# A mixed transformer-like layer stack on one core: the state space layer's long convolution in two halves, a norm of a norm from one set of statistics, one more expert weighed on ScalarE and GpSimd, and the first loads issued in the order in which they are needed

## The chip, the cores and the metric

The kernel runs on one core of one Trainium2 chip. The metric is the device time of one execution in microseconds (us), the median of several runs. A profile is one further execution taken with the hardware profiler; its span runs from the first to the last thing recorded. Engines are named as in the profile: PE is TensorE, PEld its weight loads, DVE is VectorE, ACT is ScalarE, POOL is GpSimd, SP is SyncE, which here only issues DMAs.

## What is computed

The input x has 2048 tokens of 128 features, all float32. Six sublayers follow each other, each added to its own input. A layernorm without weights stands ahead of each.

```python
x = x + 0.5 * moe(norm(x))       # 8 experts 128x128 + bias, softmax router, top one; called moe1
x = x + ssm(norm(x))             # state space layer, below; its own input norm(x) is its residual
x = x + 0.5 * moe(norm(x))       # the same weights; called moe2
x = x + 0.5 * mlp(norm(x))       # gated, 128 -> 512 -> 512 -> 512 -> 128, ternary weights; mlp1
x = x + attention(norm(x))       # 16 heads of 8, causal, rotary
x = x + 0.5 * mlp(norm(x))       # mlp2

def ssm(r):                                   # r is already normalised ("outer" norm)
    rn = norm(r) * ln_g + ln_b                # normalised once more ("inner" norm)
    x_proj, z = split(rn @ W_in.T + b_in)
    B = x_proj @ W_B.T * mean(dt)             # 16 states
    xm[t, s] = sum over u <= t of K[s, t-u] * B[u, s]     # causal convolution over all 2048 tokens
    y = (xm @ W_C.T + D_skip * x_proj) * silu(z)
    return y @ W_out.T + b_out + r
```

## The kernel before

Tokens are cut into 16 tiles of 128 (the partition dimension) and into 4 chunks of 512 (`c` = 0 to 3, 4 tiles each). Everything stays in SBUF. There is no loop over an engine's work in the ordinary sense: a planner (`Plan`) is given all steps in an order of priority, with a cost in nanoseconds for each step on each engine (`stage_jobs`, `late_jobs`), and simulates a list schedule; an engine that falls idle takes the ready step that was asked for first. The result is one fixed list of steps per engine, and the engines run their lists strictly in order, held together by semaphores. The planner also hands out the 8 PSUM banks. A cost that is wrong, or an input that the planner takes to be there and that isn't, costs nothing in itself, but a step that must wait holds up every later step of that engine's list.

The program has stretches. The first holds moe1, the norms around the state space layer and its input projections ("front"), the parameters of the convolution, then the convolution, then the tail of the state space layer and moe2. A barrier (`phase 0`) ends it. Then come mlp1 with the preparation of the first attention chunks, a second barrier, attention with a running list of row maxima (`max`), scores (`score`) and weighted values (`value`), a third barrier, and mlp2.

The parts that the change and the prediction touch:

- **First loads.** SP issues the loads of x (4 chunks, 256 KB each), the identity, the router, the experts (`mw`, 512 KB), the ssm and attention weights and the mlp weights (`fraw`, 2.8 MB), one behind the other without a wait. ACT issues `rows` (biases and parameters broadcast to all partitions, 1.67 MB) and four small ones. PE waits for identity, router and experts before its first instruction. The planner takes all of them to be there at time 0.
- **Expert biases.** `rows` is split into three bf16 parts (`ebias`): ACT L965, DVE L1211, ACT L965, DVE L1211, ACT L965. Every expert matmul on PE waits for all three.
- **Rounding.** `round` (ACT L1052) copies the 5632 mlp weights per partition into a rounded form; 11 steps `lowpart` on POOL (L906) and DVE (L1340) then look for what the rounding lost, `reload` brings the weights in again (11.8 us of DMA), and a flag for later branches is made. Nothing needs them before mlp1.
- **moe.** For each tile, PE fills two banks: per bank one bias matmul (L1500) and the product with four experts (L1501, float32, two passes). All eight experts are summed with a gate that is 0 for seven of them: ACT weighs experts 3, 4 and 7 (L983, L985, L986), DVE experts 0, 5, 1, 6 and 2 (L1256), POOL adds the parts (`mix` L880, `sum` L886 and L889) and so into X. The buffers of the parts exist for two tiles of a chunk, and ACT waits for the sum of the tile two before.
- **Norms.** Four bn_stats (L1187), four bn_aggr and an add on DVE, a power of -0.5 on POOL (L875), four tensor_scalar on DVE (L1204). The outer norm writes `xn`, POOL adds it to X (`residual`, L893), then the inner norm takes statistics of `xn` and normalises it in place.
- **Convolution.** Within a tile by a Toeplitz matrix for each state, between tiles by a state that a scan over 16 tiles carries. `conv_in` (L1540): 16 matmuls with weights `decay`, 16 columns each (one per tile), float32, so 32 passes; ACT copies to U, DVE scans (L1321), then `conv_out` (L1549, L1550): 16 with the Toeplitz weights and 16 with `powers`, 64 passes. All of it waits for the projections of chunk 3, and the tail (`unmirror` L1558, `mixc`, `skip`, `gated`, `ssmout`) of any chunk waits for all of it.

## Time and profile before

| | |
|---|---|
| median of 3 runs | 909.01 us (905.22 to 909.78) |
| profiled execution, its own time | 909.35 us |
| its span | 907.5 us |
| PE busy | 818.8 us, 90% of the span |
| DVE busy | 649.9 us, 72% |
| ACT busy | 518.8 us, 57% |
| POOL busy | 178.1 us, 20% |

The time is the span and 1.85 us around it. PE's share is high over the whole, but busy PE is not PE at full speed: the clock granted to it changes between two levels, 1.2 and 2.4 GHz, shown as 0.50 and 1.00. So a stretch is read by its clock and by what PE waited for, not by its busy share alone.

### The profile page before, as it was taken

The numbers are of one execution on the slowest core, as the hardware profiler recorded it, in microseconds if no ns is written. First come the engines' busy times: TensorE is split into PE (matmuls) and PEld (weight loads), VectorE is DVE, ScalarE is ACT, GpSimd is POOL, SyncE is SP. The second block draws the span as 40 slices with busy tenths as digits, with TensorE's granted clock in tenths as the row PEclk, the third lists the DMA queues.
The fourth block names the chain that finished last, engine by engine and source line by source line (L and its number), as shares of the span: only waits on it lengthen the run. The fifth ranks groups of instructions, "written<-read, shape, count | busy, mean of one in ns | idle before, by whom it ended". The sixth has DMA issues, their size and how long they took to land.

```text
span 907.5 us, 14144 instructions
## 1 busy us (share of the span) xinstructions
PE 818.8 (90%) x4642; PEld 419.3 (46%) x4642; DVE 649.9 (72%) x1569; ACT 518.8 (57%) x1040; POOL 178.1 (20%) x230
## 2 busy tenths in 40 slices
PE   1598698979979999799999999999999998889998
PEld 1343495536757644334443333333333332247776
DVE  4479827887384689779899988899888881037463
ACT  2463202437656545356665676665667677748675
POOL 3356521573044113102100000000000000003030
PEclk9998559989989989879999999999999999999999
DMA  8001040010003611301300000000000000000000
GB/s 279 36 3 46 0 128 1 1 47 5 1 1 92 157 40 38 90 6 31 85 14 14 1 14 15 1 14 2 14 1 1 1 2 1 1 1 2 25 3 24
DMA packets 17173, 28.17 MB, mean 31 GB/s; under 512 B 3337, under 2 KB 14105, under 8 KB 16409
## 3 DMA queue, kind: packets, MB, share of 16 engines
q1 hardware_dynamic: 15202, 25.11, 9.6%
q10 hardware_dynamic: 864, 1.84, 0.6%
q8 instruction: 49, 0.80, 0.4%
q14 instruction: 34, 0.28, 0.1%
q0 software_dynamic: 1024, 0.13, 0.1%
HBM read 19.85 MB, written 4.21 MB: 27 GB/s over the span
## 4 chain that ended last, share of the span: by engine, by line
PE 80%; DVE 7%; issue 4%; ACT 4%; DMA 2%; SPq 2%; POOL 1%; DVEq 0%; ACTq 0%; POOLq 0%
PE psum L1594 17%; PE psum L1704 15%; PE psum L1687 14%; PE psum L1666 14%; PE psum L1501 5%; ACT prob L1142 2%; PE psum L1650 2%; PE psum L1689 1%; PE psum L1668 1%; DVE xn L1204 1%; DVE mpart L1424 1%; PE psum L1500 1%; PE psum L1483 1%; DMA fraw<-in_mlp_w 1%; DMA qs_early<-mrow 1%
## 5 line engine op out<-in xcount | busy, mean ns | idle before, releaser
L1142 ACT ACTIVATE prob<-psum 128x512 f32<-128x512 f32 (+3 forms) x640 | 301.8, 536 | 167.3 <-PE psum L1687 93.2
L1424 DVE TENSOR_REDUCE mpart<-psum 128x1 f32<-128x512 f32 (+3 forms) x640 | 348.7, 601 | 48.8 <-PE psum L1668 34.9
L1704 PE MATMUL psum<-prob,vaug 128*9 128x512 f32 (+3 forms) x1280 | 152.9, 537 | 0.2 <-DVE cu L1451 0.2
L1594 PE MATMUL psum<-hidH,fw 128*128 128x512 f32 x288 | 118.0, 410 | 4.2 <-issue 3.7
L1594 PE MATMUL psum<-hidL,fw 128*128 128x512 f32 x288 | 115.0, 399 | 0.0
L1400 DVE TENSOR_TENSOR hidL<-fg,hidH 128x512 fp32r<-128x512 f32 x64 | 45.1, 708 | 62.0 <-ACT hidH L1103 62.0
L1687 PE MATMUL psum<-qs_early,ks_early 74*128 74x512 bf16 (+3 forms) x224 | 81.4, 376 | 6.7 <-DMA qs_early<-mrow 6.2
L1666 PE MATMUL psum<-ks_early,qs_early 72*128 72x512 bf16 (+1 forms) x224 | 78.3, 373 | 3.9 <-DVE mpart L1424 1.9
L1666 PE MATMUL psum<-ks_early,qs_late 72*128 72x512 bf16 (+1 forms) x224 | 78.8, 358 | 0.1
L1687 PE MATMUL psum<-qs_late,ks_early 74*128 74x512 bf16 (+3 forms) x224 | 73.7, 358 | 2.3 <-ACT prob L1142 1.9
L1501 PE MATMUL psum<-mw,XT 128*128 128x512 f32 x128 | 69.4, 625 | 0.0
L1594 PEld LDWEIGHTS psum<-hidH,fw 128*128 128x128 f32 x288 | 54.7, 190 | 21.0 <-issue 8.2
L1101 ACT ACTIVATE fg<-psum,cols 128x512 f32<-128x512 f32 x64 | 44.0, 687 | 31.4 <-PE psum L1594 31.4
L1594 PEld LDWEIGHTS psum<-hidL,fw 128*128 128x128 f32 x288 | 54.8, 190 | 13.5 <-issue 1.0
L921 POOL TENSOR_TENSOR hidL<-fg,hidH 128x512 fp32r<-128x512 f32 x24 | 31.2, 1304 | 150.7 <-ACT hidH L1076 150.6
L1668 PE MATMUL psum<-mask_qk,identb 128*128 128x128 bf16 x256 | 56.5, 223 | 0.0
L1689 PE MATMUL psum<-mask_kq,identb 128*128 128x128 bf16 x256 | 55.0, 222 | 0.0
L875 POOL TENSOR_TENSOR rstd<-vareps,neghalf 128x4 f32<-128x4 f32 x28 | 30.3, 1085 | 96.4 <-DVE vareps L1196 96.4
L1451 DVE COPY cu<-psum 128x512 f32<-128x512 f32 x16 | 10.9, 681 | 52.6 <-PE psum L1704 52.6
L1687 PEld LDWEIGHTS psum<-qs_early,ks_early 74*128 74x128 bf16 x224 | 22.3, 100 | 51.9 <-issue 28.7
L1483 PE MATMUL psum<-ident,xn 128*128 128x128 f32 x96 | 17.1, 313 | 30.0 <-DVE xn L1204 26.2
L1704 PEld LDWEIGHTS psum<-prob,vaug 128*9 128x9 f32 x1280 | 21.8, 88 | 48.1 <-issue 26.7
(168 smaller groups left out, 1228.7 us busy)
## 6 DMA issues: line engine op xcount, KB each, us to landing
fraw<-in_mlp_w SPq DMA_DIRECT2D x1, 2816.0 KB, 10.1
fw<-fraw SPq DMA_DIRECT2D x1, 2816.0 KB, 11.8
qs_early<-part_rows SPq DMA_DIRECT2D x24, 96.0 KB
ks_early<-part_rows SPq DMA_DIRECT2D x6, 384.0 KB
qs_late<-part_rows SPq DMA_DIRECT2D x24, 96.0 KB
ks_late<-part_rows SPq DMA_DIRECT2D x6, 384.0 KB
rope<-in_rope SPq DMA_DIRECT2D x8, 256.0 KB, 3.5
rows<-in_rows ACTq DMA_DIRECT2D x1, 1668.0 KB, 7.0
```

Source lines behind the costliest of these rows:

```text
L921: e.tensor_tensor(hidL[:, 0, c % 2, ob, :], fg[:, gk, :], hidH[:, 0, c % 2, ob, :].bitcast(F32), ALU.subtract).then_inc(sem["keep_low"], 1)
L1101: e.activation(fg[:, gk, :], psum[:, b, :], ACT.Gelu, scale=col(f"h{k}_s", ob)).then_inc(read[b], 1)
L1142: e.activation(prob[:, slot, lo:CH], psum[:, b, lo:CH], ACT.Exp, scale=SCALE).then_inc(read[b], 1)
L1400: e.tensor_tensor(hidL[:, k % 2, c % 2, ob, :], fg[:, gk, :], hidH[:, k % 2, c % 2, ob, :].bitcast(F32), ALU.subtract).then_inc(sem["hid_l ...
L1424: e.tensor_reduce(mpart[:, s % 2, hh, t, k:k + 1], psum[:, b, 0:n], AX.X, ALU.max).then_inc(read[b], 1)
L1501: e.matmul(psum[:, b, :], XT[:, c, tcol(t)], mw[:, CH * h:CH * (h + 1)], start=False, stop=True).then_inc(filled[b], 1)
L1594: m = e.matmul(psum[:, b, :], wt, act, start=i == 0, stop=i == n - 1)
L1666: i = e.matmul(psum[:, b, 0:n], qs[s % QS][0:KR, hh, tcol(t)], ks[k][0:KR, h, 0:n], start=True, stop=k != c)
L1668: i = e.matmul(psum[:, b, n - P:n], identb[:], mask_qk[:], start=False, stop=True)
L1687: i = e.matmul(psum[:, b, lo:CH], ks[k // TPC][:, h, tcol(k % TPC)], qs[s % QS][:, hh, lo:CH], start=True, stop=not diag)
L1689: i = e.matmul(psum[:, b, lo:lo + P], identb[:], mask_kq[:], start=False, stop=True)
L1704: i = e.matmul(psum[32 * hh:32 * hh + DK + 1, b, lo:CH], vaug[:, k, G * g + hh, :], prob[:, slot, lo:CH], start=k == 0, stop=last, skip_gr ...
```

## The change

1. **Loads.** SP loads chunk 0 of x, the identity and the router, waits for chunk 0, then issues experts and chunk 1, waits for the experts, then chunks 2 and 3, the part of `rows` with the parameters and the ssm weights, waits for these, then everything else with the mlp weights last. ACT waits for chunk 0 before it issues its loads, and loads only the biases of `rows`. The planner gets a landing time for each.
2. **Norms.** The inner norm has no statistics of its own: from the outer variance v, DVE computes both v + eps and (1 + eps) v + eps², POOL takes both powers in one instruction (8 elements instead of 4), and DVE normalises X once, with the second. The outer result, which is now needed only for the residual, is made on POOL (four tensor_scalar and the add), and only `ssmout` waits for it.
3. **moe.** Expert 2 moves from DVE to ACT (a fourth activation per tile), and POOL gets a second add in `mix`. Both moe layers use this.
4. **Convolution in two pieces** of 8 tiles. The matmuls have 8 columns instead of 16, and each piece has its own 96 passes: `conv_in` and the new step `toeplitz` need only the two chunks' projections, `conv_out` is what follows the scan. The second scan starts from the first one's last state (a copy on DVE).
5. **Planner.** Chunks of the front start 10 priority steps apart instead of 6, the expert biases come first, and many costs are restated, among them those of `max`, `score`, `value` and `evict` in attention.

```diff
-LAG = 6
+FIRST_LAG, LAG = 10, 6
+PIECES = 2
+CPP = NC // PIECES
+JP = NT // PIECES
+LANDING = {"x0": 5, "x1": 12, "x2": 16, "x3": 17, "first": 6, "experts": 12, "rows": 11, "params": 18, "cols": 11, "ssm": 20, "mlp": 38}
...
-        self.idle_at, self.ended = {engine: 0.0 for engine in ENGINES}, {}
+        self.idle_at, self.ended = {engine: 0.0 for engine in ENGINES}, {("in", name): 1000.0 * us for name, us in LANDING.items()}
...
-              "round": lambda: [(SCA, 4900, [])],
+              "round": lambda: [(SCA, 4900, [("in", "mlp")])],
...
     if stage == "residual":
-        return [(GPS, 1300, [(DVE, ("apply", "outer", *a))])]
+        return [(GPS, 3300, [(DVE, ("apply", "inner", *a))])]
...
-        return [(PE, 30 + 0.43 * n + (70 if k == s // NG else 0), [(SPQ, ("loadq", s)), (SPQ, ("loadk", k)), *behind]),
-                (DVE, 1.05 * n + 110, [(PE, key)] + ([(DVE, ("tops", s - 2))] if s >= 2 else []), 0, [key + (0,)])]
+        return [(PE, 4 + 0.42 * n + (59 if k == s // NG else 0), [(SPQ, ("loadq", s)), (SPQ, ("loadk", k)), *behind]),
+                (DVE, 1.04 * n + 147, [(PE, key)] + ([(DVE, ("tops", s - 2))] if s >= 2 else []), 0, [key + (0,)])]
...
-                (SCA, 0.83 * n + 110, [(PE, key)] + free, 0, [key + (0,)])]
+                (SCA, 0.845 * n + 169, [(PE, key)] + free, 0, [key + (0,)])]
...
-        return [(PE, 60 + 1.95 * n, [(SCA, ("score", s, k, hh)) for hh in range(G)] + [(SCA, ("val", k // TPC)), *behind, *after])]
+        return [(PE, 55 + 1.86 * n, [(SCA, ("score", s, k, hh)) for hh in range(G)] + [(SCA, ("val", k // TPC)), *behind, *after])]
...
-    steps = norm_steps("outer", c)
-    inner = norm_steps("inner", c)
-    steps += [one("residual") + inner[0]] + inner[1:]
+    steps = norm_steps("outer", c)[:2] + [[], [("apply", ("inner", c), ())], one("residual")]
...
+def conv_steps(p):
+    return [("conv_in", (p,), (ANY,)), ("toeplitz", (p,), (ANY,)), ("scan", (p,), ()), ("conv_out", (p,), ())]
...
-    plan.wave([(LAG * c, moe_steps(0, c) + front_steps(c)) for c in range(NC)] + [(1, split_steps()), (2 * LAG, param_steps())])
-    plan.wave([(0, [[("conv_in", (), (ANY,))], [("scan", (), ())], [("conv_out", (), (ANY,))]]), (0, check_steps())])
+    plan.wave([(1, split_steps())] + [(FIRST_LAG * c, moe_steps(0, c) + front_steps(c)) for c in range(NC)] + [(2 * FIRST_LAG, param_steps())])
+    for p in range(PIECES):
+        plan.run(conv_steps(p))
+    plan.wave([(0, check_steps())])
...
-            e.dma_start(mw[:], dram["expert_wT"]).then_inc(sem["ld_first"], 16)
-            for c in range(1, NC):
+            e.wait_ge(sem["x_in0"], 16)
+            e.dma_start(mw[:], dram["expert_wT"]).then_inc(sem["ld_experts"], 16)
+            e.dma_start(X[:, tile_rows(1), :], xin[:, tile_rows(1), :]).then_inc(sem["x_in1"], 16)
+            e.wait_ge(sem["ld_experts"], 16)
+            for c in range(2, NC):
                 e.dma_start(X[:, tile_rows(c), :], xin[:, tile_rows(c), :]).then_inc(sem[f"x_in{c}"], 16)
+            e.dma_start(rows[:, BIAS_N:NROW], dram["rows"][:, BIAS_N:NROW].broadcast_to((P, NROW - BIAS_N))).then_inc(sem["ld_params"], 16)
...
+            e.wait_ge(sem["ld_ssm"], 80)
...
-                e.tensor_tensor(both, both, rest[:, c % 2, t % 2, 1, :], ALU.add).then_inc(sem["rests"], 1)
+                e.tensor_tensor(both, both, rest[:, c % 2, t % 2, 1, :], ALU.add).then_inc(sem["rest1"], 1)
+                e.wait_ge(sem["rest1"], ng["mix", layer, c, t])
+                e.tensor_tensor(both, both, rest[:, c % 2, t % 2, 2, :], ALU.add).then_inc(sem["rests"], 1)
...
+                for t in range(TPC):
+                    j = TPC * c + t
+                    i = e.tensor_scalar(normed[:, t, :], X[:, j, :], meanvar[:, j, 0:1], rstd[:, 0, j:j + 1], ALU.subtract, ALU.mult)
+                i.then_inc(sem["normed"], 1)
+                e.wait_ge(sem["normed"], ng["residual", c])
+                e.tensor_tensor(X[:, tile_rows(c), :], X[:, tile_rows(c), :], normed[:], ALU.add).then_inc(sem["residual"], 1)
...
-            e.dma_start(rows[:], dram["rows"].broadcast_to((P, NROW))).then_inc(sem["ld_rows"], 16)
+            e.wait_ge(sem["x_in0"], 16)
+            e.dma_start(rows[:, 0:BIAS_N], dram["rows"][:, 0:BIAS_N].broadcast_to((P, BIAS_N))).then_inc(sem["ld_rows"], 16)
...
+                e.activation(rest[:, c % 2, t % 2, 2, :], psum[:, b0, tcol(2)], ACT.Copy, scale=gate(2)).then_inc(sem["first_c"], 1)
...
+                if which == "outer":
+                    i = e.tensor_scalar(vareps[:, 1, tile_rows(c)], meanvar[:, tile_rows(c), 1], 1.0 + EPS, EPS * EPS, ALU.mult, ALU.add)
...
-            def total(layer, c, t):
-                b0, _ = place["expert", layer, c, t, 0]
-                e.wait_ge(sem["xsum"], xsum_count["mix", layer, c, t])
-                weigh(X[:, TPC * c + t, :], layer, c, t, 2).then_inc(read[b0], 1)
...
+                if p:
+                    e.wait_ge(sem["scan"], p)
+                    e.tensor_copy(U[:, p, :, 0:1], H[:, p - 1, :, JP:JP + 1]).then_inc(sem["state"], 1)
+                    e.wait_ge(sem["state"], p)
+                e.tensor_tensor_scan(H[:, p, :, :].rearrange("p s j -> p (s j)"), carry[:].rearrange("p s j -> p (s j)"),
+                                     U[:, p, :, :].rearrange("p s j -> p (s j)"), 0.0, ALU.mult, ALU.add).then_inc(sem["scan"], 1)
...
             for s in range(S):
-                    i = e.matmul(psum[:, b, NT * s:NT * (s + 1)], decay[:, s, :], Bt[:, s, :], start=True, stop=True)
+                    i = e.matmul(psum[:, b, JP * s:JP * (s + 1)], decay[:, s, :], Bt[:, s, JP * p:JP * (p + 1)], start=True, stop=True)
...
+                    e.matmul(psum[:, b, JP * s:JP * (s + 1)], toep[:, s, :], Bt[:, s, JP * p:JP * (p + 1)], start=s == 0, stop=False, skip_group_check=True)
...
+                    i = e.matmul(psum[:, b, JP * s:JP * (s + 1)], powers[:, s, 0:P], H[:, p, s, 0:JP], start=False, stop=s == S - 1, skip_group_check=True)
```

## Rows read from the trace of the kernel before

**Rows 1.** Busy time by stretch: us; each engine's busy us (instructions); PEclk, DMA share, GB/s.

```profile
0.00:34.00 34.00, 5.35 (x19) 3.94 (x20) 12.80 (x50) 13.28 (x12) 9.52 (x12) 1.00 0.62 210
34.00:84.00 50.00, 48.59 (x152) 22.92 (x151) 40.03 (x170) 25.77 (x75) 27.73 (x50) 0.98 0.07 22
84.00:140.00 56.00, 42.53 (x160) 33.31 (x159) 31.38 (x92) 8.74 (x15) 22.44 (x25) 0.53 0.18 52
122.00:137.00 15.00, 13.81 (x64) 13.73 (x64) 0.62 (x2) 0.54 (x1) 0.38 (x1) 0.50 0.50 144
140.00:196.00 56.00, 52.71 (x225) 29.09 (x224) 47.53 (x201) 18.98 (x56) 25.44 (x49) 1.00 0.00 1
322.00:808.00 486.00, 469.90 (x3234) 179.78 (x3232) 381.61 (x790) 311.08 (x658) 34.48 (x46) 0.98 0.07 18
```

**Rows 2.** Timeline from the start to the first expert: start, us, engine, line, [idle before, releaser].

```profile
11.50 0.87 DVE L1187 BATCH_NORM_STATS2 stats<-X 128x6 f32<-128x128 f32 x4 [11.50 <-DMA X<-in_x]
...
17.22 1.35 DVE L1211 TENSOR_TENSOR rows<-rows,ebparts 32x1152 f32<-32x1152 f32 x1
...
26.53 4.90 ACT L1052 ACTIVATE fw<-fraw 128x5632 fp32r<-128x5632 f32 x1 [8.26 <-DMA fraw<-in_mlp_w]
31.45 1.16 ACT L965 ACTIVATE ebparts<-rows 32x1152 bf16<-32x1152 f32 x1
...
32.67 0.61 PE L1500 MATMUL psum<-ebparts,partsel 128*128 128x512 bf16 x1 [9.39 <-ACT ebparts L965]
```

**Rows 3.** DMA issues of whole execution: tile, KB each, median us from issue to landing.

```profile
X<-in_x SPq DMA_DIRECT2D x4, 256.0 KB, 11.1
out<-X SPq DMA_DIRECT2D x4, 256.0 KB, 2.3
```

**Rows 4.** Timeline of PE: two bias matmuls of one tile, and 8 passes of 16 columns.

```profile
47.76 0.38 PE L1500 MATMUL psum<-ebparts,partsel 128*128 128x512 bf16 x1
...
48.84 0.38 PE L1500 MATMUL psum<-ebparts,partsel 128*128 128x512 bf16 x1
...
80.71 1.04 PE L1518 MATMUL psum<-wbT,XP 128*128 128x16 f32 x8 [1.41 <-ACT XP L997]
```

**Rows 5.** Timeline of the last chunk, from its last expert of moe1 to the convolution's end.

```profile
83.33 1.91 PE L1501 MATMUL psum<-mw,XT 128*128 128x512 f32 x2
...
85.52 1.10 DVE L1204 TENSOR_SCALAR xn<-xn,meanvar,rstd 128x128 f32<-128x128 f32 x4
...
94.16 0.51 POOL L889 TENSOR_TENSOR X<-X,half 128x128 f32<-128x128 f32 x1
...
97.54 2.49 POOL L906 TENSOR_TENSOR lowdiff<-fraw,fw 128x512 f32<-128x512 f32 x2
97.61 3.02 DVE L1204 TENSOR_SCALAR xn<-X,meanvar,rstd 128x128 f32<-128x128 f32 x4
...
103.97 2.05 DVE L1204 TENSOR_SCALAR xn<-xn,meanvar,rstd 128x128 f32<-128x128 f32 x4
...
114.28 6.98 PE L1540 MATMUL psum<-Bt,decay 128*128 128x16 f32 x32 [0.83 <-DVE Bt L1287]
...
136.46 0.60 ACT L1043 ACTIVATE Ysb<-psum 128x256 f32<-128x256 f32 x1 [14.78 <-PE psum L1550]
```

**Rows 6.** Timeline behind the barrier: first matmul of mlp1.

```profile
202.36 0.78 PE L1594 MATMUL psum<-inH,fw 128*128 128x512 f32 x1 [5.86 <-issue]
```

**Rows 7.** POOL's groups, 0 to 200 us: busy us, mean ns of one; idle before.

```profile
L875 POOL TENSOR_TENSOR rstd<-vareps,neghalf 128x4 f32<-128x4 f32 x18 | 19.8, 1098 | 55.7 <-DVE vareps L1196 55.7
...
L880 POOL TENSOR_TENSOR rest<-rest 128x128 f32<-128x128 f32 x32 | 14.6, 459 | 24.2 <-ACT rest L986 24.1
L906 POOL TENSOR_TENSOR lowdiff<-fraw,fw 128x512 f32<-128x512 f32 x11 | 14.3, 1315 | 15.7 <-ACT fw L1052 11.2 <-DVE lowmax L1340 4.5
L893 POOL TENSOR_TENSOR X<-X,xn 128x512 f32<-128x512 f32 x4 | 5.1, 1268 | 1.5 <-DVE xn L1204 1.5
```

**Rows 8.** Groups of 322 to 808 us, shapes kept apart.

```profile
L1424 DVE TENSOR_REDUCE mpart<-psum 128x1 f32<-128x512 f32 x443 | 283.7, 681 | 19.4 <-PE psum L1666 11.6 <-PE psum L1668 6.0
```

More of the change, by code:

```diff
@@ L218, in stage_jobs @@
         if stage == "stats":
-            before = {"moe1": [], "outer": [(GPS, ("sum", 0, c, t)) for t in range(TPC)], "inner": [(DVE, ("apply", "outer", c))],
+            before = {"moe1": [("in", f"x{c}")], "outer": [(GPS, ("sum", 0, c, t)) for t in range(TPC)],
                       "moe2": [(DVE, ("ssmout", c))], "mlp1": [(GPS, ("sum", 1, c, t)) for t in range(TPC)],
@@ L223, in stage_jobs @@
         if stage == "aggr":
-            return [(DVE, 700, [(DVE, ("stats", which, c))]), (GPS, 1100, [(DVE, key)])]
+            outer = which == "outer"
+            return [(DVE, 900 if outer else 700, [(DVE, ("stats", which, c))]), (GPS, 1200 if outer else 1100, [(DVE, key)])]
         if stage == "apply":
-            return [(DVE, 1250, [(GPS, ("aggr", which, c))] + ([(GPS, ("residual", c))] if which == "inner" else []))]
+            return [(DVE, 1250, [(GPS, ("aggr", "outer" if which == "inner" else which, c))])]
         layer = ("mlp1", "mlp2").index(which) if which[:3] == "mlp" else None
@@ L231, in stage_jobs @@
             free = [(PE, ("down", *user))] if user else []
-        return [(PE, 650, [(DVE, ("apply", which, c)), *free])]
+        return [(PE, 550, [(DVE, ("apply", which, c)), ("in", "first"), *free])]
     if stage in ("logits", "bias", "top", "shift", "rank", "best", "pick", "gate"):
@@ L774, in build @@
         half_before, fg_slot, fg_before, rt_before, glu_place = plan.half_before, plan.fg_slot, plan.fg_before, plan.rt_before, plan.glu_place
[L775 to L778 removed]
+        high_count = {}
         for key in plan.engines[SCA]:
@@ L1166, in chunk_ready @@
                     e.wait_ge(sem["moe"], max(ng["sum", 0, c, t] for t in range(TPC)))
-                elif which == "inner":
-                    e.wait_ge(sem["xn"], nv["apply", "outer", c])
                 elif which == "moe2":
@@ L1181, in rows_of @@
             def rows_of(which, c, t):
-                return xn[:, c, t, :] if which == "inner" else X[:, TPC * c + t, :]
+                return X[:, TPC * c + t, :]
             def norm_stats(which, c):
@@ L1546, in conv_out @@
                 e.wait_ge(sem["k_in"], 16)
-                e.wait_ge(sem["scan"], 1)
+                for c in range(CPP * p, CPP * (p + 1)):
+                    bt, ft = place["zgate", c, 0]
+                    e.wait_ge(read[bt], ft + 1)
                 for s in range(S):
-                    e.matmul(psum[:, b, NT * s:NT * (s + 1)], toep[:, s, :], Bt[:, s, :], start=True, stop=False)
-                    i = e.matmul(psum[:, b, NT * s + 1:NT * (s + 1)], powers[:, s, 0:P], H[:, NT * s:NT * (s + 1) - 1], start=False, stop=True)
+                    e.matmul(psum[:, b, JP * s:JP * (s + 1)], toep[:, s, :], Bt[:, s, JP * p:JP * (p + 1)], start=s == 0, stop=False, skip_group_check=True)
```

141 lines of the change are left out of this document (78 added, 63 removed).

## The prediction

> **What bounds the kernel now.** I read the busy time by stretch first. From 322 to 808 us (attention) PE is busy 469.90 of 486.00 us at a granted clock of 0.98; from 140 to 196 us (tail of the state space layer, moe2) 52.71 of 56.00 at 1.00; from 34 to 84 us 48.59 of 50.00 [rows 1]. There PE's own work is the limit. Two stretches are otherwise, both ahead of the first barrier, and the change is aimed at both. From 0 to 34 us PE is busy 5.35 us. From 84 to 140 us it is busy 42.53 of 56.00, but the clock is 0.53, the low of the two levels: this is a chain of waits with slow matmuls in it.
>
> The timeline of the start says what ends the first wait. The first norm starts at 11.50 us, released by the load of x. PE's first expert starts only at 32.67, after 9.39 us of waiting for the third part of the biases. DVE had that part ready at 17.22 + 1.35 = 18.57, but ACT had the rounding of the mlp weights ahead of it: it waited 8.26 us for their load, ran 4.90 us from 26.53, and did the biases at 31.45 [rows 2]. The planner took that load to be there at time 0; a wait in the wrong place of one engine's list cost some 13 us.
>
> The timeline of the last chunk shows the second stretch as one chain. Its last expert ends on PE at 83.33 + 1.91 = 85.24, its last sum on POOL at 94.16 + 0.51 = 94.67, the outer norm at 97.61 + 3.02 = 100.63, the inner norm at 103.97 + 2.05 = 106.02, the projections with 114.28, and the convolution runs from there to 136.46, where ACT copies it out [rows 5]. Only then can the tail of any chunk begin. mlp1 starts at 202.36 [rows 6]; what the change wins ahead of it moves everything behind it by as much.
>
> **The parts, one by one.**
>
> *Start.* 256 KB of x took 11.1 us to land behind the other first loads; 256 KB of the output, stored with little else going on, took 2.3 [rows 3]. So x alone lands by some 3 to 5 us. Then the biases (594 KB of the 1.67 MB), the experts and chunk 1 go together, 1.36 MB: at the 210 GB/s of the first 34 us [rows 1] 6.5 us, and 2.3 for the way: 12 to 14. Three parts on ACT of 1.16 and two differences on DVE of 1.35 [rows 2] are 6.2 us: the first expert stands at 18 to 20.5, I take 19. Against 32.67 that is **-13.7 us**. Behind ACT's wait for x stand its small loads and then the biases, which need that load anyway; behind SP's waits stand the later loads and, last, the mlp weights. Rounding then comes when they are there and holds ACT for 4.90 us in the middle of the experts; ACT was busy 25.77 of 50.00 us there [rows 1], and PE has filled banks to give it, so I take nothing (up to +4.9).
>
> *Inner norm.* The stretch from 100.63 to 106.02 (statistics, power, application) goes: **-5.4**. The outer norm's power now has 8 elements; 4 took 1.098 us [rows 7], so it costs between nothing more (if the instruction is what costs) and 1.1 more (if the element is); once on the last chunk's chain. I take nothing, since the instruction is tiny. The application took 1.10 us at 85.52 but 3.02 at 97.61, where POOL ran two subtractions of 512 columns from 97.54 on [rows 5].
>
> That row has a rule: the Trainium skill, "SBUF — State Buffer", section "SBUF: two separate sides", says that VectorE and GpSimd share one pair of ports that an instruction of either can hold until it ends. It speaks against the change, which gives GpSimd more; if all of GpSimd's added time came off VectorE's, the gain would shrink as in the second rival.
>
> *Backlog.* From the last expert to the last sum 9.4 us passed, since DVE was full. DVE loses per tile one of five weighings, and per chunk one statistics and one application. What is left is a chain of activations, two weighings and adds, which I put at 5: **-4.5** (nothing if the queues stay as full; -6).
>
> *Clock on the chain.* Its matmuls ran at the low level; if PE has other chunks' work between them, the two projections and the B product take half, about **-2** (0 to -4).
>
> *Convolution.* 32 passes of 16 columns took 6.98 us at the low level, 0.218 each [rows 5]; 8 such passes took 1.04 at the high one, 0.13 each [rows 4]. Weights are loaded for every pass, so I give 8 columns the same price. The serial part was 114.28 to 136.46, 22.2 us; now it is the second piece's 96 passes, 20.9 at the low level or 12.5 at the high one, with ACT's copy and the scan behind the Toeplitz passes: -1.3 to -9.7. I take **-5**, as PE comes to it from fuller work. From 122 to 137 us it was busy 13.81 of 15.00 with such passes and the clock stood at 0.50 throughout [rows 1].
>
> The Trainium skill, "TensorE: Matmul & The Clock Gate", Part 1, says that steady matmuls release the full clock; by it the term would be -9.7. The row does not agree.
>
> *Second set of passes.* The first piece is new PE work: 96 passes, 12.5 to 20.9 us. It needs only chunks 0 and 1 and can run while the last chunk's chain leaves PE free. Free there: from the last expert to conv_in some 15 us less its own projections. What remains of that room, and more, is filled with the tails of chunks 0 and 1, which no longer wait for chunk 3. Passes ahead of time and passes too many: **0** (from -8 to +10, if the first piece lands among the experts).
>
> *GpSimd.* Per tile four adds of 0.459 us [rows 7] = 1.84, against 2.16 of PE (two banks, 48.84 - 47.76 = 1.08 each [rows 4]): still below. The residual becomes four tensor_scalar and an add of 1.268 [rows 7]. No tensor_scalar of POOL is in the trace; between nothing and twice an add of the same 128 columns, 0 to 3.7 us for four; I take the add, so 3.1 in all. Over the front POOL gets 16 x 0.46 + 4 x 1.84 and loses four inner powers of 1.1: some 10 us (to 15 with dear powers) on 27.73 busy of 50.00 [rows 1]. It fits, but a residual of 3.1 us or a subtraction of 1.315 [rows 7] in front of a sum makes ACT wait, which must not overwrite its parts: **+3** (0 to +12).
>
> *moe2.* PE was busy 52.71 of 56.00 [rows 1], so DVE's relief wins nothing; GpSimd's 16 x 0.46 fits into 25.44 of 56. **0** (-2 to +3).
>
> *Attention.* Only the planner's figures change, and so the order. A row maximum over 512 columns took 681 ns [rows 8]; the planner had 648 and gets 679. With PE at 469.90 of 486.00, a perfect order would win 16 us; I take **0**, -5 to +5.
>
> Sum: -13.7 - 5.4 - 4.5 - 2 - 5 + 0 + 3 = -27.6. From the profiled execution's own 909.35, which lies 0.3 above the median of 909.01, that gives **881.7 us**; mlp1 would start near 175.
>
> **The rivals.**
>
> *PE packs fully.* If every gap is filled, the front is only PE's work: 5.35 + 48.59 + 42.53 x 0.53 + 52.71 = 129 us at the high level, 12.5 more for the new passes, less 4 that precede the first expert: 137.5 from 19 us, and 6.4 from 196 to mlp1: 163 instead of 202.4. Time **870**. For it: 97% busy from 34 to 84 us [rows 1]. Against: the chain of the last chunk, the clock.
>
> *GpSimd sets the pace.* Its 10 to 15 added us, residuals and subtractions among them, all hold the experts, and DVE's applications take 3 us as at 97.61. Then +12.5 stands where I have +3: **891**. For it: POOL's last sum already comes 9.4 us behind the last expert [rows 5]. Against: 27.73 of 50.00 busy [rows 1].
>
> *The loads do not come sooner.* If 11.1 us is the start itself and not the crowd, x lands at 11.5, the biases 8.8 later at 20.3, the first expert is at 27, and the start wins 6: **889.5**. Against: 2.3 us for the same size later.
>
> *Slower.* The new order in attention makes PE wait. There are 160 blocks of scores and values (16 steps of 4 to 16); from (27.6 + 4.5)/160 = 0.2 us lost in each, the kernel is slower than before, near **914**. Against: ACT and DVE are busy 311 and 382 of 486 us [rows 1], so PE has somebody ready nearly always, and the new figures lie nearer the rows.
>
> **Chances.** Forecast 0.45, full packing 0.22, GpSimd 0.18, loads 0.10, slower in attention 0.05. The range takes in the three rivals that still win and the bounds of clock, passes and attention on either side: 864 to 897. Half a per cent, 4.5 us, is about what a measurement here can tell from no change: faster 0.94, the same 0.02 (a half of what the attention order can lose), slower 0.04.
>
> **What would show it.** First statistics at 3 to 5 us, first expert at 18 to 20.5, and the rounding behind it. No statistics of `xn`; the last chunk's norm under 6 us from its last sum. The first piece of the convolution ahead of the last chunk's projections, tails of chunks 0 and 1 ahead of the second piece, whose passes show by 0.13 or 0.218 us which level they had. mlp1 near 175 us, and from there to the end the same 705 us within 5. Wrong: an ACT list that waits for POOL's sums, a PE that still has long idle time between the last expert and the second piece, or a second half of another length.

## The result and the profile after

| | before | after |
|---|---|---|
| median (15 runs each) | 909.01 us (905.22 to 914.35) | 922.4 us (915.0 to 927.36) |
| ratio | | 1.0141, 95% interval 1.011 to 1.0172 |
| profiled execution | 909.35 us, span 907.5 | 915.0 us, span 913.2 |

The change made the kernel slower by 1.4%; forecast was 881.7. The profiled execution of after is the fastest of its 15, so its trace shows less of the loss than the median has. Over these 15 the time goes with the granted clock (915.0 us at a mean of 0.942, the median 922.4 at 0.935, 926.47 at 0.924), and one execution of e12 below, at 0.734, took 1037 us and counts in no ratio.

The span splits at mlp1's first matmul. It starts at 185.94 us instead of 202.36 [rows 6], so the front won 16.4 where 27 was forecast. From there to the end it takes 727.3 us (913.2 - 185.9) instead of 705.1. These 22.2 us lie in attention: from its first eviction to its last 491.0 us pass (320.7 to 811.7), in the kernel before 468.9 (336.4 to 805.3). Neither part gave what was forecast, and the second had been put at nothing.

Busy time of after by the stretches of [rows 1], same columns:

```profile
0.00:34.00 34.00, 14.90 (x51) 8.74 (x52) 18.92 (x71) 13.18 (x28) 13.55 (x21) 1.00 0.61 210
34.00:84.00 50.00, 48.40 (x210) 28.77 (x209) 38.44 (x147) 32.61 (x84) 44.75 (x71) 0.96 0.08 22
84.00:140.00 56.00, 54.32 (x253) 42.04 (x254) 27.38 (x84) 9.17 (x20) 23.86 (x28) 0.64 0.18 52
122.00:137.00 15.00, 15.00 (x55) 10.96 (x55) 6.30 (x28) 2.86 (x7) 1.00 (x1) 0.50 0.00 0
140.00:196.00 56.00, 48.42 (x174) 26.24 (x171) 46.38 (x173) 28.27 (x78) 39.47 (x72) 0.94 0.06 21
322.00:808.00 486.00, 463.04 (x3078) 172.01 (x3076) 371.89 (x750) 295.24 (x631) 31.93 (x43) 0.96 0.06 16
```

POOL went from 27.73 to 44.75 busy of 50.00 between 34 and 84 us. From 84 to 140 PE is now busy 54.32 of 56.00, but still at a low clock (0.64, and 0.50 from 122 to 137, with PE busy without a gap). In attention the clock is 0.96 instead of 0.98.

The timeline of the start, beside [rows 2]:

```profile
9.51 0.17 DVE L1385 TENSOR_SCALAR glu_s<-cols 128x4 f32<-128x4 f32 x1 [9.51 <-DMA cols<-in_cols]
...
9.85 0.86 DVE L1218 BATCH_NORM_STATS2 stats<-X 128x6 f32<-128x128 f32 x4
...
14.94 0.60 ACT L1000 ACTIVATE XT<-psum 128x512 f32<-128x512 f32 x1 [6.59 <-PE psum L1517]
15.43 1.15 ACT L995 ACTIVATE ebparts<-rows 128x1152 bf16<-128x1152 f32 x1
...
20.78 1.16 ACT L995 ACTIVATE ebparts<-rows 32x1152 bf16<-32x1152 f32 x1 [1.36 <-DVE rows L1244]
...
22.04 0.58 PE L1535 MATMUL psum<-ebparts,partsel 128*128 128x512 bf16 x1 [4.51 <-issue]
```

The wait for the mlp weights is gone from the bias parts. But DVE's list begins with three small operations on `cols`, which landed at 9.51; the first statistics stand behind them, at 9.85. ACT's list in turn begins with a copy (`XT`) that hangs on this norm; the first bias part stands behind it, at 15.43. The first expert comes at 22.04.

The timeline of the last chunk, from its last expert of moe1 to moe2, and mlp1's first matmul, beside [rows 5] and [rows 6]:

```profile
73.02 1.02 PE L1536 MATMUL psum<-mw,XT 128*128 128x512 f32 x2
...
76.67 0.37 ACT L1013 ACTIVATE rest<-psum,gates 128x128 f32<-128x128 f32 x1 [5.52 <-POOL X L910]
...
80.68 3.37 POOL L919 TENSOR_SCALAR normed<-X,meanvar,rstd 128x128 f32<-128x128 f32 x4 [0.19 <-DVE xn L1237]
...
84.14 1.26 POOL L922 TENSOR_TENSOR X<-X,normed 128x512 f32<-128x512 f32 x1
...
89.23 0.45 POOL L910 TENSOR_TENSOR X<-X,half 128x128 f32<-128x128 f32 x1
...
89.72 0.87 DVE L1218 BATCH_NORM_STATS2 stats<-X 128x6 f32<-128x128 f32 x4 [6.13 <-POOL X L910]
...
92.37 1.66 POOL L894 TENSOR_TENSOR rstd<-vareps,neghalf 128x8 f32<-128x8 f32 x1 [0.24 <-DVE vareps L1229]
...
96.71 2.05 DVE L1237 TENSOR_SCALAR xn<-X,meanvar,rstd 128x128 f32<-128x128 f32 x4
...
109.02 3.64 PE L1577 MATMUL psum<-Bt,decay 128*128 128x8 f32 x32
...
112.51 5.93 PE L1588 MATMUL psum<-Bt,toep 128*128 128x8 f32 x32
118.30 6.97 PE L1594 MATMUL psum<-H,powers 128*128 128x8 f32 x32
...
185.94 0.79 PE L1638 MATMUL psum<-inH,fw 128*128 128x512 f32 x1 [5.35 <-issue]
```

The chain now hangs on POOL. The residual of the chunk before (3.37 + 1.26 us) stands on POOL between the sums of the last chunk; ACT waits 5.52 and DVE 6.13 for POOL's sums. The last sum ends 15.6 us behind the last expert (89.68 - 74.04); in the kernel before these were 9.4.

### The profile page after: what moved, and what is told of

It reads as the page before. It is cut to its first block, busy times and chain, and to the rows that moved or that the text cites. A ratio compares the mean times of both kernels' runs of the same rounds, so it can differ in the third digit from the quotient of the medians.

```text
span 913.2 us, 14379 instructions
## 1 busy us (share of the span) xinstructions
PE 838.2 (92%) x4738; PEld 429.3 (47%) x4738; DVE 638.5 (70%) x1491; ACT 522.1 (57%) x1074; POOL 203.6 (22%) x275
## 4 chain that ended last, share of the span: by engine, by line
PE 81%; DVE 6%; issue 4%; ACT 3%; POOL 3%; DMA 3%; ACTq 0%; DVEq 0%; POOLq 0%
PE psum L1638 17%; PE psum L1748 16%; PE psum L1710 14%; PE psum L1731 13%; PE psum L1536 4%; ACT prob L1175 2%; DVE mpart L1458 2%; PE psum L1694 2%; DMA qs_early<-mrow 2%; PE psum L1733 2%; PE psum L1594 1%; PE psum L1712 1%; PE psum L1517 1%; PE psum L1588 1%; PE psum L1535 1%
## 5 line engine op out<-in xcount | busy, mean ns | idle before, releaser
L1175 ACT ACTIVATE prob<-psum 128x512 f32<-128x512 f32 (+3 forms) x640 | 296.8, 536 | 194.9 <-PE psum L1731 104.5
L1748 PE MATMUL psum<-prob,vaug 128*9 128x512 f32 (+3 forms) x1280 | 157.2, 544 | 0.2 <-DVE cu L1485 0.2
L1731 PE MATMUL psum<-qs_early,ks_early 74*128 74x512 bf16 (+3 forms) x224 | 78.1, 384 | 11.5 <-DMA qs_early<-mrow 10.2
L1710 PE MATMUL psum<-ks_early,qs_early 72*128 72x512 bf16 (+1 forms) x224 | 81.7, 390 | 5.7 <-DVE mpart L1458 4.0
L1710 PE MATMUL psum<-ks_early,qs_late 72*128 72x512 bf16 (+1 forms) x224 | 76.1, 359 | 0.3 <-DVE mpart L1458 0.3
L1731 PE MATMUL psum<-qs_late,ks_early 74*128 74x512 bf16 (+3 forms) x224 | 70.2, 359 | 3.3 <-ACT prob L1175 2.4
L1638 PEld LDWEIGHTS psum<-hidH,fw 128*128 128x128 f32 x288 | 54.2, 188 | 20.9 <-issue 8.3
L972 POOL DMA_DIRECT2D qs_early<-mrow x16 | 8.7, 545 | 209.3 <-DVE mrow L1477 209.3
L1710 PEld LDWEIGHTS psum<-ks_early,qs_early 72*128 72x128 bf16 x224 | 21.6, 102 | 58.2 <-issue 35.8
L1485 DVE COPY cu<-psum 128x512 f32<-128x512 f32 x16 | 10.9, 682 | 52.8 <-PE psum L1748 52.8
L972 POOL DMA_DIRECT2D qs_late<-mrow x16 | 8.5, 534 | 175.4 <-DVE mrow L1477 175.4
## 6 DMA issues: line engine op xcount, KB each, us to landing
fraw<-in_mlp_w SPq DMA_DIRECT2D x1, 2816.0 KB, 10.4
fw<-fraw SPq DMA_DIRECT2D x1, 2816.0 KB, 12.5
```

Source lines behind the costliest of these rows:

```text
L1175: e.activation(prob[:, slot, lo:CH], psum[:, b, lo:CH], ACT.Exp, scale=SCALE).then_inc(read[b], 1)
L1638: m = e.matmul(psum[:, b, :], wt, act, start=i == 0, stop=i == n - 1)
L1710: i = e.matmul(psum[:, b, 0:n], qs[s % QS][0:KR, hh, tcol(t)], ks[k][0:KR, h, 0:n], start=True, stop=k != c)
L1731: i = e.matmul(psum[:, b, lo:CH], ks[k // TPC][:, h, tcol(k % TPC)], qs[s % QS][:, hh, lo:CH], start=True, stop=not diag)
L1748: i = e.matmul(psum[32 * hh:32 * hh + DK + 1, b, lo:CH], vaug[:, k, G * g + hh, :], prob[:, slot, lo:CH], start=k == 0, stop=last, skip_gr ...
```

## The experiments

"The six figures" are the planner's costs in `stage_jobs` for a row maximum (PE, DVE), a score (PE, ACT), a value (PE) and an eviction (DVE). "Pairs" are counted in the list that the planner writes for PE: two score blocks with no row maximum or value between them, up to the last maximum. "Attention" is from the first eviction's start to the last's. Each ratio is to executions of the kernel before that were timed along with that run; their medians lie between 909.0 and 910.3 us.

| run | median us | ratio to before, 95% | mlp1 at | attention us | pairs |
|---|---|---|---|---|---|
| before | 909.01 | | 202.4 | 468.9 | 63 |
| after | 922.4 | 1.011 to 1.0172 | 185.9 | 491.0 | 153 |
| e1 after, old figures | 901.46 | 0.9845 to 0.9925 | 192.0 | 471.7 | 60 |
| e2 before, new figures | 939.37 | 1.0278 to 1.0357 | 199.6 | 491.8 | 155 |
| e3 before, new loads | 908.33 | 0.9943 to 0.999 | 199.6 | 467.8 | 64 |
| e4 after, one piece | 932.65 | 1.0204 to 1.0291 | 188.4 | 491.4 | 153 |
| e5 after, old PE figures | 908.27 | 0.9974 to 1.0021 | 191.2 | 475.0 | 84 |
| e6 e1, PE dearer | 906.75 | 0.9943 to 0.999 | 189.4 | 479.1 | 9 |
| e7 e1, expert back on DVE | 903.87 | 0.991 to 0.9959 | 197.1 | 469.0 | 60 |
| e8 e1, residual's norm on DVE | 896.01 | 0.983 to 0.9893 | 187.6 | 468.9 | 60 |
| e9 after, K loaded later | 912.66 | 1.0009 to 1.0065 | 186.9 | 485.9 | 153 |
| e10 after, lead 0.8 | 928.13 | 1.0149 to 1.0258 | 186.1 | 500.3 | 167 |
| e11 e8, K loaded later | 893.49 | 0.9781 to 0.9882 | 187.4 | 466.0 | 60 |
| e12 e11, lead 0.55 | 899.55 | 0.9817 to 0.9957 | 187.6 | 468.3 | 74 |
| e13 e1, old loads | 907.03 | 0.9924 to 0.9983 | 199.7 | 469.2 | 60 |
| e14 e1, inner norm as before | 906.43 | 0.9904 to 0.9968 | 197.4 | 468.6 | 60 |
| e15 e11, one piece | 897.5 | 0.9815 to 0.9927 | 193.0 | 467.6 | 60 |
| e16 e11, moe2 ahead | 894.55 | 0.9761 to 0.9894 | 186.1 | 468.4 | 60 |

The columns of mlp1 and attention are of one profiled execution each. Six of these (after, e1, e5, e6, e9, e10) have the same lists in the front, and mlp1 starts between 185.9 and 192.0 in them, 188.6 on average: below some 4 us that column tells nothing.

### The second half: e1 and e2, then e5 and e6

e1 (e2 puts the six new lines into the kernel before):

```diff
-  (PE, 4 + 0.42 * n + (59 if masked else 0), ...)     # row maximum, score
+  (PE, 30 + 0.43 * n + (70 if masked else 0), ...)
-  (DVE, 1.04 * n + 147, ...)   (SCA, 0.845 * n + 169, ...)
+  (DVE, 1.05 * n + 110, ...)   (SCA, 0.83 * n + 110, ...)
-  (PE, 55 + 1.86 * n, ...)     (DVE, 690, ...)        # value, eviction
+  (PE, 60 + 1.95 * n, ...)     (DVE, 650, ...)
```

> The changed kernel with the six planner figures of attention (score, row maximum, value, eviction) set back to those of before; no instruction is added or taken away, only the order of the second half can differ. Theory F (the new figures make the order of attention worse): from mlp1's first matmul to the end 705 to 710 us again instead of 727, mlp1 still near 186, so 893 to 898 us. Theory S (the front leaves the planner's engines in another state, and that alone upsets the order): no change, 912 to 925. If both share it: between, 900 to 912.

> The kernel before with only the six new figures of attention. Theory F: the second half grows by some 20 us and the time comes to 925 to 932. Theory S: within 3 us of before, 906 to 912.

Both ways the attention follows the figures and not the front: 491.0, 491.8 and 491.4 us with the new ones, 467.8 to 471.7 in e1, e3 and the kernel before. Theory F holds. By the medians the figures cost 922.4 - 901.5 = 20.9 us in the changed kernel and 30.4 in the one before, more than the 16 to 23 that I expected there; in the traces of that pair the attention grew by 22.9. No instruction differs between after and e1, only their order. The trace of e1 is the slowest of its four executions (905.11) and that of after the fastest of 15, so I compare their attention (19.3 us apart) and not their spans (9.9).

e5 sets back only PE's two lines (30 + 0.43 n, 70); e6 has all six set back and PE dearer, 80 + 0.43 n.

> The changed kernel with two of the six figures set back: those of TensorE for a block of scores and of row maxima (30 + 0.43 n and 70 for the masked block, in place of 4 + 0.42 n and 59). In the list of TensorE two score blocks stand next to each other, with no row maximum between them, 84 times, against 153 in the changed kernel and 60 with all six set back. Theory D (each such pair costs what 491.0 - 471.7 us make of 93 pairs, 0.21 us): first to last eviction 477 us, time 904 to 910. Rival (the other four figures do it: DVE's and ACT's dearer rows, which are what the planner had wrong): 485 to 491 us between the evictions, 915 to 922.

> The six figures set back and TensorE's two blocks made dearer than they are, 80 + 0.43 n instead of 30 + 0.43 n. Pairs of score blocks fall from 60 to 9. Theory D: 471.7 - 51 x 0.21 = 461 us between the evictions, time 888 to 893, faster than both kernels. Rival (what is lost comes from a few waits for the rows at the changes of chunk, not from the pairs; a planner with wrong figures makes a worse list): 470 to 480 us between the evictions, 900 to 910.

PE's two lines alone give 14.1 of the 20.9 us back, with 475.0 us of attention where theory D said 477. e6 refutes theory D as a rule: with 9 pairs the attention is longer (479.1), not shorter. The pairs mark the bad order of the new figures, and a list that alternates strictly is no better.

What the order does is in PE's waits and in its clock. PE's own waits from the first eviction to the last, first after, then e1 (us, times, longest):

```profile
PE psum L1731 <- DMA qs_early<-mrow: 9.9, 2, 8.7
PE psum L1731 <- ACT prob L1175: 7.4, 24, 0.5
PE psum L1710 <- DVE mpart L1458: 3.3, 12, 0.7
```

```profile
PE psum L1731 <- DMA qs_early<-mrow: 6.8, 1, 6.8
PE psum L1731 <- ACT prob L1175: 6.4, 20, 0.5
PE psum L1710 <- DVE mpart L1458: 0.6, 3, 0.3
```

Windows of the whole attention, of the stretches at the low clock within it, and around the change to step 8, after and then e1 (columns as in [rows 1]):

```profile
320.70:811.70 491.00, 467.33 (x3116) 174.14 (x3114) 373.24 (x755) 298.13 (x640) 31.93 (x43) 0.96 0.06 17
359.40:383.30 23.90, 14.40 (x48) 4.87 (x49) 11.21 (x24) 4.54 (x9) 1.05 (x2) 0.50 0.28 60
482.30:496.00 13.70, 13.70 (x47) 4.25 (x45) 9.96 (x19) 4.62 (x9) 0.00 (x0) 0.50 0.00 0
639.30:642.70 3.40, 3.40 (x14) 0.99 (x15) 2.62 (x5) 0.81 (x2) 0.00 (x0) 0.50 0.00 0
472.00:480.00 8.00, 6.58 (x56) 2.60 (x48) 7.56 (x18) 1.82 (x7) 1.03 (x2) 1.00 0.07 19
480.00:496.00 16.00, 15.40 (x54) 4.97 (x54) 11.38 (x21) 5.92 (x11) 0.00 (x0) 0.57 0.03 11
```

```profile
328.50:800.20 471.70, 455.42 (x3122) 172.41 (x3120) 371.21 (x754) 303.04 (x640) 32.09 (x43) 0.99 0.06 17
375.80:389.40 13.60, 9.57 (x31) 3.21 (x31) 5.76 (x10) 4.56 (x8) 0.00 (x0) 0.50 0.11 30
480.00:488.00 8.00, 7.83 (x56) 3.17 (x54) 7.79 (x16) 5.47 (x13) 0.00 (x0) 1.00 0.10 31
```

PE stands idle for 23.67 us (491.00 - 467.33) in after and for 16.28 in e1, 7.4 more: 3.1 of that for the row maxima's store, 2.7 for DVE, 1.0 for ACT. And PE is busy at the low clock for 31.50 us (14.40 + 13.70 + 3.40) in after and for 9.57 in e1. If work at the low level takes twice as long (the passes of the convolution below took 6.97 us where they took 3.64), half of it is lost: 11.0 us more. Idle time and clock together are 18.4 of the 19.3 us between the two traces, and the clock is the larger part. e5 says the same: PE is idle for 19.95 us there, but busy at the low clock for only 10.26, so most of what PE's two figures give back is the clock.

The low clock follows a stretch in which PE has gaps. From 476.2 to 480.5 us, ahead of step 8, the first of a chunk with more keys, after has row maxima only: from 472 on DVE is busy 7.56 of 8.00, ACT 1.82, and PE waits in small gaps, 6.58 busy. Then the clock is at its low level, 0.57 over 16 us with PE busy 15.40. In e1 ACT and DVE both have work there (5.47 and 7.79), PE is busy 7.83, and the clock stays at 1.00. That the gaps are what lowers the clock is argued from this order of events; no run shows it apart from the rest.

The Trainium skill, "TensorE: Matmul & The Clock Gate", section "A second HAM failure mode: psum-queue depth-cycling", says that when PSUM banks are cycled PE idles briefly between groups of matmuls and the clock swings between its two levels, and that throughput is lost there and not in the single matmul. The trace is in line with it: 6.58 of 8.00 busy in small gaps, and the clock at 0.57 behind them.

### The row maxima's store: e9 to e12

e9:

```diff
 def loadk(c):
+    if c >= NC // 2:
+        s = NG * (c - 1)
+        e.wait_ge(sem[f"mrows{s % QS}"], 16 * MR * (s // QS + 1))
```

(and the same dependency in the planner). e10 has LEAD 0.8 instead of 0.45.

> The changed kernel, new figures kept; only the load of the third and fourth chunk's K rows waits until the row maxima of steps 4 and 8 have landed, so that this store of 8 KB no longer lies among 1.4 MB of loads. Theory G (the loss sits at the changes of chunk, where TensorE waits for the row maxima and then runs at 1.2 GHz): the wait of 8.7 us at step 4 falls to 0 to 2 and the low clock behind it goes, 491.0 falls to 476 to 483 us between the evictions, time 907 to 914. Theory D (pairs of score blocks, 153 as before, at 0.21 us): 488 to 492 us, 917 to 923.

> The changed kernel, new figures kept; row maxima are asked for earlier (a lead of 0.8 of a step instead of 0.45). In TensorE's list the work between the last row maximum of a step and its first score grows at the changes of chunk (steps 4, 8, 12) from 2.8, 4.4, 9.6 us to 4.8, 11.0, 22.6; pairs of score blocks stay, 167 against 153. Theory G: the low clock at steps 8 and 12 goes, 491.0 falls to 472 to 480 us, time 903 to 911. Theory D: 491 to 496 us, 920 to 927.

The timeline of after at step 4 (SP, POOL, PE), and of e9 at the same place:

```profile
359.10 1.19 SPq L859 DMA_DIRECT2D ks_late<-part_rows  x3
...
361.94 1.05 POOL L972 DMA_DIRECT2D qs_early<-mrow  x2 [7.91 <-DVE mrow L1477]
...
373.03 0.61 PE L1731 MATMUL psum<-qs_early,ks_early 74*128 74x512 bf16 x1 [8.66 <-DMA qs_early<-mrow]
```

```profile
363.07 1.05 POOL L975 DMA_DIRECT2D qs_early<-mrow  x2 [7.92 <-DVE mrow L1480]
...
365.26 1.14 SPq L862 DMA_DIRECT2D ks_late<-part_rows  x3
...
365.30 0.63 PE L1734 MATMUL psum<-qs_early,ks_early 74*128 74x512 bf16 x1
```

A store of 8 KB (two of 4) that lands in 1.6 us elsewhere (median) took up to 10.5 behind 1.2 MB of K rows, and PE stood for 8.66 us. With K behind the store the first score comes 2.2 us after its issue. By the medians this is worth 9.7 us under the new figures (912.66), a time in theory G's range; in the traces it is 5.1. But G's second half, that the low clock goes with the wait, did not come: the attention is 485.9 us, not 476 to 483. Windows of e9, the attention and its stretches at the low clock:

```profile
321.80:807.70 485.90, 470.52 (x3116) 175.32 (x3115) 373.49 (x755) 298.30 (x640) 31.92 (x43) 0.96 0.06 17
360.50:377.60 17.10, 16.21 (x59) 6.12 (x63) 12.26 (x26) 6.03 (x11) 1.05 (x2) 0.50 0.37 84
473.20:490.20 17.00, 16.00 (x54) 5.42 (x54) 11.51 (x21) 6.13 (x11) 0.00 (x0) 0.50 0.36 82
633.60:640.40 6.80, 6.59 (x26) 1.54 (x26) 4.57 (x8) 1.57 (x3) 0.00 (x0) 0.50 0.00 0
```

PE's idle time falls from 23.67 to 15.38 us, and the low clock is as long as in after (40.9 us against 41.0), now with PE busy for 38.80 of it instead of 31.50. What is left of the new figures' cost, behind the store, is the order and the clock that goes with it. The kernel before has the same wait for the store, 5.5 us long. Row maxima further ahead (e10) are no remedy either: the attention became longer (500.3), with a low clock in four other places.

> The best kernel so far (six figures set back, outer normalisation of the residual on VectorE; 896.0 us) with the late load of the K rows as well. Theory G: the wait for the row maxima at step 4 goes there too (3.6 us in that run, up to 6.8 in others, and some 15 us of low clock behind it): 460 to 465 us between the evictions instead of 468.9, time 886 to 892. Rival (TensorE is fed by DVE and ACT there and the wait is made up later): 467 to 470 us, 894 to 898.

> The same with a lead of 0.55 instead of 0.45: the work ahead of the first score grows from 4.4, 7.4, 14.8 us to 5.1, 9.7, 18.4 at steps 4, 8, 12, pairs stay at 60. Theory G: where steps 8 and 12 have no low clock any more there is nothing left to win, within 2 us of the run without it. Rival (more lead gives DVE a steadier load): 3 to 6 us faster.

e11 is 2.5 us faster than e8, less than expected, and its attention 2.9 us shorter. e12 is slower than e11, and neither expectation held: its executions but the one at 1037 us took 896.84 to 900.36 us, the four of e11 891.8 to 893.68. Its pairs did not stay at 60 either; counted in its list they are 74.

### The front: e3, e4, e7, e8, e13 to e16

> The kernel before with only the new order of first loads, the landing times in the planner and the bias parts first in its list. The first expert should stand at 20 to 22 us instead of 32.67. Theory A (the front is a chain, what the start wins stays): mlp1 10 to 12 us sooner, 897 to 900. Theory B (the start is caught up with, because DVE and PE are full afterwards): mlp1 3 to 7 us sooner, 902 to 906. Theory S adds that attention may differ by several us, since the planner enters it in another state.

> The changed kernel with the six figures set back (901.5 us; mlp1 at 186 to 192 in seven runs with this front, mean 188.6) and the first loads, landing times and the place of the bias parts as before; only the inner normalisation, the expert, the pieces and the first lag stay. Theory C (with VectorE relieved the start is no longer caught up with): first expert near 32, mlp1 7 to 11 us later, 196 to 200, 908 to 912. Theory B (a late start is caught up with, as in the kernel before, where 10 us of start were worth 3): mlp1 190 to 193, 902 to 906.

e3 takes the new loads, LANDING and the early bias parts into the kernel before; e13 takes the same out of e1. In e3 the first expert stands at 22.6 us, 10 sooner, and mlp1 only 2.7 sooner; a window of e3:

```profile
60.00:84.00 24.00, 16.38 (x58) 7.80 (x56) 23.01 (x101) 8.38 (x21) 16.08 (x27) 0.98 0.00 0
```

DVE is busy 23.01 of 24.00 and PE 16.38: with DVE as full as that, the start is caught up with. With DVE relieved (e13) the same loads are worth 11.1 us of mlp1's start against the mean of 188.6 (7.7 against e1's own trace), 5.6 of the median. It is theory B for the kernel before and theory C for the changed one, both with less than their numbers: the times are 908.33 (B: 902 to 906) and 907.03 (C: 908 to 912).

e7 gives the one more expert back to DVE (`total` on DVE, one ACT weighing and one POOL add fewer). e8 moves the residual's normalisation:

```diff
-  return [(GPS, 3300, [(DVE, ("apply", "inner", *a))])]
+  return [(DVE, 1250, [(DVE, ("apply", "inner", *a))]), (GPS, 1300, [(DVE, key)])]
-  # POOL: four tensor_scalar into normed, then the add
+  # DVE: four tensor_scalar into normed; POOL: the add
```

> The changed kernel with the six figures set back (901.5 us) and the one more expert given back to VectorE: ScalarE and GpSimd lose one weighing and one add per tile, VectorE gets one weighing. Theory P (GpSimd, 44.75 busy of 50.00 us from 34 to 84, sets the pace of the front): mlp1 no later or up to 4 us sooner than 192, 897 to 901. Theory V (VectorE set the pace and the edit relieved it): mlp1 4 to 10 us later, 905 to 912.

> The changed kernel with the six figures set back and the outer normalisation of the residual (four operations of 0.8 us per chunk on GpSimd) done by VectorE behind the inner one; GpSimd keeps the add. Theory P: the residual no longer stands for 4.6 us in front of the last sums, mlp1 2 to 6 us sooner, 896 to 900. Rival: VectorE is as full, and the chain to the last chunk gets its 1.1 to 2 us: no change within 2 us, 900 to 903.

e8 is 5.5 us faster than e1. Timeline of the last chunk in it:

```profile
73.53 1.02 PE L1537 MATMUL psum<-mw,XT 128*128 128x512 f32 x2
...
84.09 0.45 POOL L910 TENSOR_TENSOR X<-X,half 128x128 f32<-128x128 f32 x1
...
84.57 0.87 DVE L1211 BATCH_NORM_STATS2 stats<-X 128x6 f32<-128x128 f32 x4 [1.28 <-POOL X L910]
```

From the last expert to the last sum 10.0 us (84.54 - 74.55) instead of 15.6 (in after, and in e1 too): theory P holds for the residual. For the expert it does not: e7 is 2.4 us slower by the median, within what these runs tell apart, and mlp1 is 5 us later, as theory V had it. That POOL was full is true; which of its work stood in the way was the residual.

e4 and e15 set PIECES = 1; e14 restores the inner statistics, power and application.

> The changed kernel with the convolution in one piece (all four chunks), everything else as changed. If the two pieces win what I forecast (5 us) mlp1 comes 4 to 6 us later, near 191; if the 96 more passes on PE cost as much as they win, it stays within 2 us of 186; if they cost more than they win, it comes sooner. The second half by theory F stays at 727 us, by theory S it changes by anything up to 20 us.

> The fastest kernel so far (six figures set back, outer normalisation of the residual on VectorE, late load of K; 893.5 us, mlp1 at 187.4) with the convolution in one piece. If two pieces win what I forecast, mlp1 is 5 us later, 898 to 899. If the first piece, whose passes ran at 1.2 GHz from 73 to 98 us, costs as much as it wins: 892 to 895. If it costs more (it stands in front of the last chunk's projections): 887 to 891.

> The changed kernel with the six figures set back and the inner normalisation as before: its own statistics, power and application on VectorE and GpSimd, the residual one add on GpSimd. By my forecast's term mlp1 comes 5 us later than 188.6, 906. Rival (what the edit took from VectorE it put on GpSimd, four operations of 0.8 us per chunk, and GpSimd is the fuller one): mlp1 within 2 us of 188.6, 900 to 903; by the run with that work on VectorE (896.0) the inner statistics alone are worth the 5 us more.

In e15 two pieces are worth 4.0 us of the median (5.6 of mlp1's start), as forecast. e4's mlp1 says nothing (188.4 against 188.6), but its median is 10 us above that of after. The trace shows 5.1 of them (920.13 against 915.0); its other executions had a lower granted clock (0.924 to 0.917, the profiled one 0.938), and why was not found. e14 is 5.0 us slower than e1 by the median, as forecast for the inner norm, though the intervals overlap. That is net of what the edit gives back to GpSimd: against e8, which has as many normalisations on VectorE and no second statistics, e14 is 10.4 us slower.

e16 asks for the tails and for moe2 up to its gates of chunks 0 and 1 ahead of the second piece:

```diff
+  plan.run(conv_steps(0))
+  plan.wave([(3 * c, (tail_steps(c) + moe_steps(1, c))[:14]) for c in range(CPP)])
+  plan.run(conv_steps(1))
```

> The fastest kernel so far with moe2 of the first two chunks, up to its router and gates, asked for ahead of the second piece of the convolution. Theory E (TensorE idles or runs single chains for 14 us between the last pass and the first expert of moe2): the first expert follows the last pass within 4 us, mlp1 6 to 10 us sooner, 884 to 888. Rival (TensorE is full from 84 to 140 us at 1.2 GHz, so an order takes nothing away): mlp1 within 2 us, 892 to 895.

The first expert follows the last pass within 1.2 us (133.06 against 131.89), and nothing is won: 894.55 against 893.49. PE is busy 56.00 of 56.00 us from 84 to 140 in both, at 0.62 and 0.63: an order takes nothing away there.

## Why the prediction was wrong, point by point

The 33.3 us between 881.7 and the profiled 915.0 are 10.9 of front (mlp1 at 185.94, forecast near 175) and 22.2 of second half. The median lies another 7.4 us higher, which no trace shows.

**The step that failed: Attention, "I take 0, -5 to +5".** It measured +22.2 in the profile and 20.9 by e1. The row it rested on was right (681 ns; the planner's new 679 is nearer), and so was "the new figures lie nearer the rows". What failed is the step from there to the order: better figures did not make a better list, e1 and e2 show. The argument against the rival "Slower", that ACT and DVE are busy so much that PE has somebody ready nearly always, took an average for what happens at the changes of chunk, where ACT was busy 1.82 of 8.00 us. That rival was what happened, with 22.2/160 = 0.14 us a block on average, concentrated at those places; but it too spoke only of waiting, and of the 19.3 us between after and e1 PE's waiting is 7.4, while 11.0 are work at the low clock, which my term for attention left out. I gave it 0.05.

**The front**, by the chain of the last chunk (before from [rows 5] and [rows 6]; us):

| from, to | before | after | change | forecast |
|---|---|---|---|---|
| 0, last expert of moe1 ends | 85.24 | 74.04 | -11.2 | -13.7 (start) |
| last sum ends | 9.4 | 15.6 | +6.2 | -4.5 (backlog), +3 (GpSimd) |
| inner norm applied | 11.4 | 9.1 | -2.3 | -5.4 |
| first pass of the convolution | 8.3 | 10.3 | +2.0 | -2 (clock on the chain) |
| last pass done | 22.2 | 16.3 | -5.9 | -5 |
| mlp1 | 65.9 | 60.7 | -5.2 | 0 (moe2) |

*Start*: the mechanism was right, the size 3 short (22.04, not 19). The biases landed at 9.2 us (3.70 + 5.5), before the forecast 12 to 14, but ACT began their first part only at 15.43, behind a transpose's copy that hung on a norm that hung on `cols`; from there the parts took 6.5 us, where I had 6.2. That the whole of it stays was true only together with DVE's relief (e3, e13).

*Backlog and GpSimd*: wrong, in sign for their sum. The rival "GpSimd sets the pace" described it: a residual in front of a sum. I put the four operations at 0.46 each, the nearest row; they measured 0.82 on average, and the residual 4.6 us where I had 3.1. The other chunks' residual delays the last chunk's sums; taking it from POOL gave 5.5 us (e8). The group of POOL in after, 0 to 200 us:

```profile
L894 POOL TENSOR_TENSOR rstd<-vareps,neghalf 128x4 f32<-128x4 f32 (+1 forms) x16 | 19.9, 1247 | 28.4 <-DVE vareps L1227 21.2 <-issue 6.9 <-DVE vareps L1229 0.2
...
L919 POOL TENSOR_SCALAR normed<-X,meanvar,rstd 128x128 f32<-128x128 f32 x16 | 12.9, 821 | 1.6 <-DVE xn L1237 1.6
```

*Inner norm*: worth what I said (e14: 5.0), but not on the chain as I placed it: the power with 8 elements took 1.66 us where 4 took 1.02, and the application waited until 96.71 behind other work of DVE, though its power ended at 94.03. "Under 6 us from its last sum" was 9.1.

*Clock on the chain*: the term of -2 came out as +2.0. The last chunk's projections took 3.75 us for four matmuls, as in the kernel before, and output products of the tails (104.36 to 106.88 and 107.69 to 109.02) stand between them and the first pass.

*Convolution*: the passes lie between 3.64 and 6.97 us for 32, of which 6.97 is 0.218 each, the price I had for the low level. "As PE comes to it from fuller work" held for less than 5 of the 16.3 us. Windows of after over the three sets of passes:

```profile
109.00:112.50 3.50, 3.50 (x34) 3.50 (x33) 3.36 (x16) 0.00 (x0) 0.00 (x0) 1.00 0.70 206
112.50:118.30 5.80, 5.80 (x35) 5.80 (x34) 1.61 (x11) 0.28 (x1) 0.38 (x1) 0.60 0.86 249
118.30:125.20 6.90, 6.90 (x34) 6.90 (x35) 2.13 (x8) 0.00 (x0) 2.05 (x2) 0.50 0.37 108
```

PE has no gap in them (16.20 of 16.20), and the clock goes from 1.00 to 0.50. So the sum lies between the two ends that I gave, 12.5 and 20.9 us, and the term of -5 came out (-5.9 here, 4.0 by e15). The rule of the Trainium skill that I had cited there, "TensorE: Matmul & The Clock Gate", Part 1, that steady matmuls release the full clock, does not hold for these passes.

*moe2*: put at 0, the stretch from the last pass to mlp1 became 5.2 us shorter. The tails of chunks 0 and 1 run ahead of the second piece, as I had expected, but I had put that gain nowhere in the sum; no run takes it apart.
